# Regrouping the tokens that a two-layer mixture-of-experts kernel deals to its experts

**Profiler page.** One profiled execution on the slowest core, in us unless ns is written; L12 is line 12 of the kernel. 1 busy time (PEld: TensorE's weight loads), 2 busy tenths in 40 slices (PEclk: granted clock), 3 DMA queues, 4 the chain that ended last, 5 costly groups with the idle time before them and its releaser, 6 DMA issues. The chain is left out here.

```text
span 1233.4 us, 24642 instructions
## 1 busy us (share of the span) xinstructions
PE 1005.0 (81%) x6976; PEld 643.5 (52%) x6976; DVE 770.0 (62%) x3150; ACT 779.6 (63%) x1503; POOL 750.6 (61%) x777
## 2 busy tenths in 40 slices
PE   3438554599998999995788998899999999999884
PEld 2335322388886888882233444445556456655332
DVE  6999898311112355574789567887964358873765
ACT  3225332477776677783556666788778886777663
POOL 0077777777775677773577777772577047701773
PEclk9658677799999898996789998999999999999997
DMA  8879611377764887978222214443333346621332
GB/s 319 255 231 307 233 52 52 102 216 222 233 200 142 222 247 213 254 199 281 52 65 80 69 60 113 116 129 93 96 120 112 88 114 185 183 66 50 91 90 71
DMA packets 249870, 185.78 MB, mean 151 GB/s; under 512 B 37840, under 2 KB 231056, under 8 KB 249744
## 3 DMA queue, kind: packets, MB, share of 16 engines
q1 hardware_dynamic: 225168, 133.83, 36.3%
q0 software_dynamic: 24576, 50.38, 14.3%
HBM read 87.66 MB, written 96.47 MB: 149 GB/s over the span
## 5 line engine op out<-in xcount | busy, mean ns | idle before, releaser
L1400 POOL DMA_INDIRECT picked_rows<-slots_out,index x384 | 373.9, 974 | 256.2 <-issue 186.6
L1383 POOL DMA_INDIRECT slots_in<-xn,index x384 | 375.6, 978 | 210.5 <-issue 117.8
L944 ACT ACTIVATE work<-ps 128x1024 f32<-128x1024 f32 (+3 forms) x384 | 290.6, 811 | 61.0 <-PE ps L1604 58.5
L1504 PE MATMUL ps<-weights,xs_t 128*128 x1152 | 214.0, 327 | 5.8 <-issue 3.7
L1231 DVE SCALAR_TENSOR_TENSOR hid<-gate_t,ps 128x256 f32<-128x256 f32 x200 | 83.6, 420 | 185.3 <-ACT gate_t L855 178.7
L1504 PEld LDWEIGHTS ps<-weights,xs_t 128*128 128x128 f32 x1152 | 163.2, 194 | 48.5 <-issue 36.8
L1623 PE MATMUL ps<-work,values 128*9 128x512 f32 (+3 forms) x1536 | 168.4, 514 | 18.1 <-DVE work L1330 16.2
L1523 PE MATMUL ps<-weights,hid_t 64*128 (+1 forms) x1152 | 165.4, 285 | 5.9 <-ACT hid_t L870 3.7
L1523 PEld LDWEIGHTS ps<-weights,hid_t 64*128 64x128 f32 (+1 forms) x1152 | 140.3, 190 | 38.7 <-issue 34.5
L1330 DVE TENSOR_TENSOR work<-work,causal 128x512 f32<-128x512 f32 x128 | 88.1, 689 | 78.4 <-ACT work L944 77.8
L878 ACT ACTIVATE y_rows<-ps 128x512 f32<-128x512 f32 x152 | 90.9, 598 | 57.8 <-PE ps L1523 54.5
(11 more groups left out here) (160 smaller groups left out, 1356.2 us busy)
## 6 DMA issues: line engine op xcount, KB each, us to landing
slots_out<-y_rows SPq DMA_DIRECT2D x144, 256.0 KB
slots_in<-q_stack SPq DMA_DIRECT2D x24, 1024.0 KB, 7.4
xs_own<-slots_in SPq DMA_DIRECT2D x96, 256.0 KB
weights<-weights_dram SPq DMA_DIRECT2D x48, 128.0 KB
slots_in<-xn,index POOLq DMA_INDIRECT x384, 2.2
heads_out<-slots_in SPq DMA_DIRECT2D x24, 256.0 KB
hid<-slots_in SPq DMA_DIRECT2D x24, 256.0 KB
picked_rows<-slots_out,index POOLq DMA_INDIRECT x384
```

Of the source, the lines that this page charges most:

```text
L944: nc.scalar.activation(prob[:, s % 2, 2 * p:2 * p + 2, c0:CH], ps[:, u.bank:u.bank + 2, c0:CH], ACT.Exp, scale=HD ** -0.5).then_inc(draine ...
L1383: nc.gpsimd.indirect_dma_start(out=slots_in[layer][g], out_offset=bass.IndirectOffsetOnAxis(ap=index[layer][:, tile, k:k + 1], axis=0), in ...
L1400: nc.gpsimd.indirect_dma_start(out=to, out_offset=None, in_=slots_out[layer][g], in_offset=bass.IndirectOffsetOnAxis(ap=index[layer][:, ti ...
L1504: last = mm(ps[:, u.bank, j * wide:(j + 1) * wide], cols[:, (a * k + j) * P:(a * k + j + 1) * P], w, start=True, stop=True)
```

**Starting point.**

| | before |
|---|---|
| median of 3 runs | 1231.25 us (1230.71 to 1235.06) |
| profiled execution, its own time | 1235.2 us |
| span of the profiled execution | 1233.4 us |
| PE busy | 1005.0 us (81%) |
| DVE, ACT, POOL busy | 770.0 (62%), 779.6 (63%), 750.6 us (61%) |
| moved by DMA | 185.78 MB, mean 151 GB/s |

**Reference program.**

```python
# layer 0
xn = _layernorm(x, axis=-1)
s = _L0_attn_ref(xn, ...)            # lru, then a two-layer MLP with relu
g = _silu(_L0_ffn_ref(xn, ...))      # 64 experts, top 8, and a shared one
x = x + s * g
# layer 1
xn = _layernorm(x, axis=-1)
s = _L1_attn_ref(xn)                 # q = k = v = xn, causal, 16 heads
g = _silu(_L1_ffn_ref(xn, ...))      # 32 experts, top 4, and a shared one of width 512
x = x + s * g

# one mixture (layer 1)
scores = jax.nn.softmax(flat @ router_w.T + router_bias, axis=-1)
topk_scores, topk_idx = jax.lax.top_k(scores, TOPK)
h = silu(einsum('nd,ehd->neh', flat, gate_w)) * einsum('nd,ehd->neh', flat, up_w)
expert_out = einsum('neh,edh->ned', h, down_w)
sel = take_along_axis(expert_out, topk_idx[:, :, None], axis=1)
out = (sel * topk_scores[:, :, None]).sum(axis=1) + shared expert
```

**Patch.** The groups become 8, 12 and 12 tiles in layer 0 and 20 and 12 in layer 1. With the rule above layer 0 then has 128, 160 and 160 blocks (448 where it had 384) and layer 1 112 and 80 (192 as before). The last group of layer 0 uses the tanh form of silu, which the shared expert and layer 1 use already, so that the exponentials of attention, which wait for the last block of the other form on ACT, may begin before the last group is through. For layer 1 the weights of the shared expert are loaded ahead of those of the routed experts and have a semaphore of their own. At the start, the identity and the first tiles are loaded first, and the engines wait for the other constants only where they first need them. All due times are new. The first three of the four buffers for loaded quads of layer 0 are now memory of their own (one was part of another tile).

```diff
-GROUPS = (((0, 16), (16, 32)), ((0, 16), (16, 32)))
+GROUPS = (((0, 8), (8, 20), (20, 32)), ((0, 20), (20, 32)))
...
+LAST_SILU = group_end(0, len(GROUPS[0]) - 2)
...
 def tanh_quad(i):
-    return QUADS[i][0] == "shared" or QUADS[i][1] == 1
+    return QUADS[i][0] == "shared" or i > LAST_SILU
...
 # attention: what the first scores wait for
-                   ring("ACT", ("gu", LAST_L0, 0), c == 0), ...
+                   ring("ACT", ("gu", LAST_SILU, 0), c == 0), ...
...
 # shared expert of layer 1
-        pe(t, 0.5, ("sx", c), [("ACT", ("rows", "x1", c)), ("SP", ("weights1", 4))] + ...
+        pe(t, 0.5, ("sx", c), [("ACT", ("rows", "x1", c)), ("SP", ("weights1", 0))] + ...
...
-DUE_SHARE0 = 1040.2
-DUE_CLEAR = ((3.4, 7.8), (110.9, 40.4))
-DUE_ROUTE0 = (-39.3, -37.5, -20.1, -8.3, 9.8, 14.2, 17.8, 18.6)
-DUE = dict(weights0=73.2, weights0_each=16.7, shared0=132.7, lru=67.4, lru_each=15.1, lru_step=8.4, quads0=(90.2, 311.1),
-           gathers0=(414.3, 619.5), weights1=244.6, deal1=(769.6, 718.9), scatters1=(-33.2, 771.3), quads1=(770.6, 784.8),
-           attention=(468.4, 559.7, 639.9, 848.6), ...
+DUE_SHARE0 = 206
+DUE_CLEAR = ((3.4, -6.8), (79.3, 9.3), (99.7, -6.6))
+DUE_ROUTE0 = (-1.1, 1.5, 9.9, 11.6, 39.1, 41.2, 44.7, 46.6)
+DUE = dict(weights0=1.6, weights0_each=3.2, shared0=-331.8, lru=43.0, lru_each=23.1, lru_step=-0.4,
+           quads0=(28.2, 107.9, 277.2), gathers0=(433.2, 630.1), weights1=952.4, deal1=(673.1, 702.5),
+           scatters1=(249.8, 487.4), quads1=(751.0, 803.6), attention=(536.0, 163.4, 662.0, 820.3), ...
...
-        xs_own = sb("xs_own", [P, 2, QUAD, D])
+        xs_own = sb("xs_own", [P, 3, QUAD, D])
...
-            for c in range(2):
-                sp.dma_start(x_in[:, c, :, :], tile_rows(x, c * NT, NT)).then_inc(x_loaded[c], 16)
-            sp.dma_start(ident_sb[:, :], constants[:, C_ID:C_ID + P]).then_inc(s_const, 16)
+            sp.dma_start(x_in[:, 0, :, :], tile_rows(x, 0, NT)).then_inc(x_loaded[0], 16)
+            sp.dma_start(ident_sb[:, :], constants[:, C_ID:C_ID + P]).then_inc(s_ident, 16)
+            sp.dma_start(x_in[:, 1, :, :], tile_rows(x, NT, NT)).then_inc(x_loaded[1], 16)
+            sp.dma_start(small_sb[:, :], small).then_inc(s_const, 16)
             sp.dma_start(heads_out[:, :], constants[:, C_SEL:C_END]).then_inc(s_sel, 16)
...
 # weights of layer 1: the shared expert's first
-                    if j < 4:
-                        sp.dma_start(gu1..., weights1...[:, 8 * j:8 * j + 8, :]).then_inc(s_weights1, 16)
+                    if j == 0:
+                        sp.dma_start(shared1_w..., weights1...[:, M1:U1, :]).then_inc(s_shared1, 16)
                     else:
-                        sp.dma_start(shared1_w..., weights1...[:, M1:U1, :]).then_inc(s_weights1, 16)
+                        units = slice(8 * (j - 1), 8 * j)
+                        sp.dma_start(gu1..., weights1...[:, units, :]).then_inc(s_weights1, 16)
...
 # PE's program (ACT's and DVE's waits for constants move into their loops likewise)
-            pe.wait_ge(s_const, 16 * 7)
-            pe.wait_ge(masks_cast, 1)
+            pe.wait_ge(s_ident, 16)
...
+                if consts_due and kind != "xT":
+                    consts_due = False
+                    pe.wait_ge(s_const, 16 * 6)
```

More of the change, by code:

```diff
@@ L137, with __init__ @@
 class Piece:
-    def __init__(self, due, cost, entry, after, fills, drains):
+    def __init__(self, due, cost, entry, after, fills, drains, late):
         self.due, self.cost, self.entry, self.after, self.fills, self.drains = due, cost, entry, after, fills, drains
+        self.late = late
 class Use:
@@ L153, in pieces, with put @@
     table, latest = {}, {}
-    def put(engine, due, cost, entry, after=(), fills=(), drains=(), chain=None):
+    def put(engine, due, cost, entry, after=(), fills=(), drains=(), chain=None, late=0.0):
         chain = (engine, chain or entry[0])
@@ L158, in put @@
         latest[chain] = (engine, entry)
-        table[engine, entry] = Piece(due, cost, entry, follow + list(after), fills, drains)
+        table[engine, entry] = Piece(due, cost, entry, follow + list(after), fills, drains, late)
     def pe(due, cost, entry, after=(), fills=None):
@@ L171, in norm @@
             after = [("DVE", ("norm", which, c, len(NORM_PARTS) - 1))]
-        put("ACT", t, 1.15, ("rows", which, c), list(after) + list(full), chain=which)
+        put("ACT", t, 1.4, ("rows", which, c), list(after) + list(full), chain=which)
     def ring(engine, entry, old):
@@ L333, in attention @@
                 pe(t, 0.38 * width + 0.07, ("S", c, s), [(STACK_BY[g], ("stack", c, g, w)) for w in range(2)] +
-                   ring("ACT", ("gu", LAST_L0, 0), c == 0), [(("S", c, s, p), (2 * p, 2)) for p in range(2)])
+                   ring("ACT", ("gu", LAST_SILU, 0), c == 0), [(("S", c, s, p), (2 * p, 2)) for p in range(2)])
                 for p in range(2):
                     old = [("PE", ("PV", c, s - 2) if s >= 2 else ("PV", c - 1, last - 1 + s))] if s >= 2 or c else []
-                    first = [("DVE", ("z2T", CHUNKS - 1)), ("ACT", ("gu", LAST_L0, 0))] if c == 0 and s < 2 else []
+                    first = [("DVE", ("z2T", CHUNKS - 1)), ("ACT", ("gu", LAST_SILU, 0))] if c == 0 and s < 2 else []
                     put("ACT", t, 0.1 + 0.85 * width, ("S", c, s, p), [("PE", ("S", c, s))] + old + first, drains=[("S", c, s, p)])
@@ L355, in shared1 @@
         old = c > 0
-        pe(t, 0.5, ("sx", c), [("ACT", ("rows", "x1", c)), ("SP", ("weights1", 4))] + ring("SP", ("keep1", c - 1), old))
+        pe(t, 0.5, ("sx", c), [("ACT", ("rows", "x1", c)), ("SP", ("weights1", 0))] + ring("SP", ("keep1", c - 1), old))
         put("ACT", t, 0.5, ("sx", c), [("PE", ("sx", c))] + ring("SP", ("keep1", c - 1), old), drains=[("sx", c)])
@@ L388, in pieces @@
     for j in range(5):
-        put("SP", d["weights1"], 0.5, ("weights1", j), [("PE", ("dn", LAST_L0))])
+        put("SP", d["weights1"], 0.5, ("weights1", j), [("PE", ("dn", LAST_L0))], late=4 + 7 * j)
     for g, tiles in enumerate(GROUPS[1]):
@@ L400, in pieces @@
     return table
-DUE_SHARE0 = 1040.2
-DUE_CLEAR = ((3.4, 7.8), (110.9, 40.4))
-DUE_ROUTE0 = (-39.3, -37.5, -20.1, -8.3, 9.8, 14.2, 17.8, 18.6)
-DUE = dict(weights0=73.2, weights0_each=16.7, shared0=132.7, lru=67.4, lru_each=15.1, lru_step=8.4, quads0=(90.2, 311.1),
-           gathers0=(414.3, 619.5), weights1=244.6, deal1=(769.6, 718.9), scatters1=(-33.2, 771.3), quads1=(770.6, 784.8),
-           attention=(468.4, 559.7, 639.9, 848.6), shared1=(783.9, 792.3, 819.0, 824.4, 872.4, 883.6, 932.3, 950.6),
-           gathers1=(1024.2, 862.1), slot0=3.6, slot1=3.7, scores=37.0, shared1_step=1.2, shares1=298.6)
+DUE_SHARE0 = 206
[3 more added lines that the diff above has]
+           quads0=(28.2, 107.9, 277.2), gathers0=(433.2, 630.1), weights1=952.4, deal1=(673.1, 702.5),
+           scatters1=(249.8, 487.4), quads1=(751.0, 803.6), attention=(536.0, 163.4, 662.0, 820.3),
+           shared1=(744.0, 750.1, 812.5, 835.1, 851.6, 889.5, 954.4, 1005.3), gathers1=(1192.6, 1336.4), slot0=5.8,
+           slot1=1.6, scores=27.7, shared1_step=22.5, shares1=218.6)
 O_BANK, SINGLES = 7, (4, 5, 6)
@@ L477, in plan @@
                 until[engine] = now + piece.cost
-                seen = until[engine] + SEEN[engine]
+                seen = until[engine] + SEEN[engine] + piece.late
                 events.add(until[engine])
@@ L588, in two_layers @@
         count_i = sb("count_i", [P, E0], I)
-        blocks_f = sb("blocks_f", [P, E0])
+        blocks_f = count_i[:, :].bitcast(F)
         cum = sb("cum", [P, E0])
@@ L622, in two_layers @@
         heads_out = sb("heads_out", [P, CH])
-        xs = [xs_own[:, 0, :, :], xs_own[:, 1, :, :]]
-        xs += [half.rearrange("p (t d) -> p t d", t=QUAD) for half in (heads_out[:, :], hid[:, QUAD * P:2 * QUAD * P])]
+        xs = [xs_own[:, i, :, :] for i in range(3)] + [hid[:, QUAD * P:2 * QUAD * P].rearrange("p (t d) -> p t d", t=QUAD)]
         rden = sb("rden", [P, NT, 4])
@@ L640, in two_layers @@
         cleared = [sem(f"cleared{g}") for g in range(len(GROUPS[0]))]
-        s_const, s_sel, s_weights0, s_weights1 = map(sem, ("s_const", "s_sel", "s_weights0", "s_weights1"))
+        s_ident, s_const, s_sel, s_weights0, s_weights1, s_shared1 = map(
+            sem, "s_ident s_const s_sel s_weights0 s_weights1 s_shared1".split())
         masks_built, masks_cast, lam_exp, lam_done, sel_done, ones_set = map(
@@ L690, in _ @@
         def _(sp):
-            for c in range(2):
-                sp.dma_start(x_in[:, c, :, :], tile_rows(x, c * NT, NT)).then_inc(x_loaded[c], 16)
-            sp.dma_start(ident_sb[:, :], constants[:, C_ID:C_ID + P]).then_inc(s_const, 16)
+            sp.dma_start(x_in[:, 0, :, :], tile_rows(x, 0, NT)).then_inc(x_loaded[0], 16)
+            sp.dma_start(ident_sb[:, :], constants[:, C_ID:C_ID + P]).then_inc(s_ident, 16)
```

(52 more changed lines are left out.)

**Outcome.** New time over old: 0.9614, so faster.

The changed kernel took 1184.32 us (median of 3 runs, 1183.71 to 1186.18) where the kernel before took 1231.25 us. The ratio is 0.9614 with a 95% interval of 0.9589 to 0.9639, 47 us faster.

The account below looks back on a forecast made before the run. POOL's scatters, and behind them PE's blocks, were taken to pace layer 0, and mostly PE layer 1. From 1231 us, 34 for layer 0's earlier end and 14 for overlap and shorter end gave 1183 us, range 1150 to 1222.

Parts of the forecast that it names:

- The scatters start some 20 us sooner, near 43 us: Layer 0, POOL: halved routing ahead lets scatters start near 43 us instead of 62.9 and end near 372 instead of 392.
- The danger that clears and weights would keep the first scatter near 63 us: Layer 0's start: first scatter stays near 63 us, added blocks stay on PE's path, giving 1256 us; slower had chance 0.09.
- Layer 0's blocks end 34 us sooner, at 486 instead of 520 us: Layer 0's end, PE: last group has 40 quads, 114 us after the last scatter, instead of 48 in 137 us.
- The 46 us of added blocks fall into PE's idle time before 245 us: Layer 0, PE: 16 added quads cost 46 us but fall where PE waited for scattered rows before 245 us.
- The gathers follow the scatters directly: POOL, after layer 0's scatters: gathers no longer wait for the first group's stores, said to hold POOL 29.8 us.
- 14 us for the overlap and the shorter end: After layer 0's blocks: scores beside last blocks, and four fewer tiles in the last gathers (21 us off POOL), together 14 us.

**Why the time came out as predicted, and how far for the reason given.**

The forecast was 1183 us with a range of 1150 to 1222, and 1184.32 us was measured. That the total came so near is in part luck: 34 of the 48 us in the sum were credited to the smaller first group, and two parts of the change that made most of the gain were left out.

The main cause of the gain is the code apart from the groups, with an order of work that uses it: the loads and waits at the start, and the shared expert's weights of layer 1 loaded first. With all groups as before, the rest of the change kept and new due times (by which a planner orders the work) searched for it, the kernel took 1190.75 us, a ratio of 0.9652 (0.9625 to 0.9679) to the kernel before, which is 43 of the 47 us. On the kernel before, the start alone gave 0.9772 (0.9738 to 0.9805), the shared weights first alone 0.9805 (0.9773 to 0.9836), the overlap of scores with layer 0's last group alone 0.9944 (0.9920 to 0.9969), and new due times alone, which each of the three also had, 0.9961 (0.9942 to 0.9979). Less the due times' 0.4%, that is 1.9, 1.6 and 0.2%, and together with the due times 4.0%, near the 3.5% that all of them at once gave. For the shared weights the way is shown: the wait of PE for them, 13.5 us with new due times alone, went, and PE's idle time between 500 and 600 us fell by 12.3 us. For the start only the worth is shown.

- *The scatters start some 20 us sooner, near 43 us, as half as many tiles are routed ahead of them.* Right in direction, a little small: 62.9 to 36.4 us. With two groups in layer 0 and the new start it was 56.4 us, so about 6 us came from the start and 20 us from the smaller group. That this matters was shown directly: holding the first scatter back by 28 us, with nothing else changed, cost some 18 us at the end. The danger that clears and weights would keep the first scatter near 63 us did not come, though the clears were what it waited for last.
- *Layer 0's blocks end 34 us sooner, at 486 instead of 520 us.* The difference was near, 28.7 us, and both times were wrong: the last down matmul ended at 562.1 us before and 533.4 us after. The windows' row that ends at 520 us was read as the end of the blocks, and its 275 us as the time of all 96 quads (four blocks each), 2.86 us a quad. Only some 84 of them lie in it (670 of 768 gate and up matmuls). From the last scatter at 390.4 us to 562.1 us PE went through the last 50, 3.4 us each.
- *The 46 us of added blocks fall into PE's idle time before 245 us, and so cost nothing.* They did fill it: PE's idle time before 250 us went from 126.6 to 77.0 us. What failed is to credit the groups with the whole gain at the blocks' end. With two groups in layer 0, the rest of the change kept and an order searched for it, the kernel took 1187.85 us, 3.5 us from the change: PE was busy 35.0 us less and idle 36.1 us more, so against the changed kernel the added blocks cost what they saved. That is no general price of the groups. With layer 1 in 16 and 16 tiles and orders searched for both, three groups in layer 0 took 1162.36 us and two 1190.75 us: PE was busy 39.4 us longer and idle 73.5 us less. The regrouping was thus worth 3.5 us in one pair and 28 us in the other. The sum was over ends of stages on POOL's path; with PE at 81 to 88% of the span it had to be over PE's busy and idle time.
- *The gathers follow the scatters directly.* Right: they began at 367.6 instead of 406.8 us, 0.3 us behind the last scatter where POOL had stood 15.4 us. The wait of 29.8 us that was named for it lay elsewhere, at 984.7 us in layer 1.
- *14 us for the overlap and the shorter end.* The end behind layer 1's last block went from 103.2 to 87.0 us, 16 us. Four tiles fewer are gathered there, but that is not all of it: with 16 and 16 tiles and another order it was 94.6 us. The overlap was worth little: taken away, with due times to suit, the kernel took 1188.12 us (ratio 0.9661, 0.9606 to 0.9716).
- *Left out of the sum: the shared expert's weights.* The kernel before had the wait in its trace, 10.7 us of PE in one piece behind layer 0, for a load issued last of five that landed 24 us behind layer 0's last block. The order of loads at the start was left out likewise, apart from the scatters. In the changed kernel these omissions made up for what the groups did not bring.

What stays open: an order alone can move much, and the kernels with other groups, or with parts of the change left out or alone, have due times searched for them, while the changed kernel has those it came with. With layer 1 in 16 and 16 tiles the kernel took 1162.36 us, 22 us less than the change, and 28 us of PE's idle time went before 600 us, ahead of layer 1's blocks. No code was searched twice, and the new groups were not tried on the code of before. So neither the price of the 20 and 12 tiles, nor the worth of three groups in layer 0, nor the shares of the parts are settled to better than such a shift. The kernel with the start alone also has the planner's new cost for a pass of rows on ACT, which wasn't tried apart.

PE's clock is a part of the sum too. With the groups of before and orders searched for both, the granted clock from 500 to 600 us was 0.78 with the wait for the shared weights and 0.88 without it. One matmul form of the shared expert took 592 ns at the median and 1222 ns at most in the changed kernel, a factor near two, which fits the two levels, 2.4 and 1.2 GHz. The mean granted clock rose from 0.905 to 0.931 with the change. So idle time that goes away seems to give back busy time as well: the groups of PE's work that the blocks have no part in took 31 us less, while the blocks' own groups grew by 47 us, which is how 16 more quads raised PE's busy time by only 16.8 us. That the clock makes all of the 31 us was not tested apart. The Trainium skill, "TensorE: Matmul & The Clock Gate", under "What's actually happening", says that the throttled clock is the default and that activity releases it. In the kernel before, the trace agrees behind the first 20 us: the granted clock was 0.56 from 50 to 100 us, where PE was busy for 19.7 us, and 0.97 from 250 to 500 us, where it was busy 95%. In the first 20 us it doesn't, as the clock was 1.00 there with PE busy for 4.8 us.

**What to carry to other kernels.**

When one engine is busy for most of the span (PE 81 to 88% here), add up a change in that engine's busy and idle time, stretch by stretch, and not in the ends of stages: work that fills a hole is still work. Three groups in layer 0 put 35 to 39 us more work on PE; they took 36 us of its idle time away in one pair of kernels and 74 us in another, so the same regrouping was worth 3.5 or 28 us. Look through that engine's list of waits for single long ones (10.7 us here for weights that were loaded last); to load them first is cheap, and it alone was worth 1.6%. When a schedule is tuned, compare variants only with their schedules tuned alike, and see from the windows whether a difference lies where the changed part acts at all.

**What the runs showed of the hardware.**

The zeros for the slots of layer 0 and the first loads of blocks meet on SP's queue and on the DMA engines. SP's queue in the changed kernel (start, length, line, operation):

```profile
116.23 10.61 SPq L732 DMA_DIRECT2D slots_in<-q_stack  x3
127.02 1.19 SPq L727 DMA_DIRECT2D xs_own<-slots_in  x1
```

and PE at that time, with all engines' windows below it:

```profile
141.56 1.11 PE L1423 MATMUL ps<-ident_sb,xs_own 128*128 128x128 f32 x4 [15.12 <-DMA xs_own<-slots_in]
...
127.00:142.00 15.00, 0.44 (x2) 0.44 (x3) 5.51 (x23) 0.14 (x1) 11.39 (x12) 0.50 1.03 344
```

Three clears of 1 MB held SP's queue for 10.6 us ahead of the first load of a block. The last scatter of this group was issued at 117.3 us and a scatter took 2.2 us to land at the median, so the load, issued at 127.0 us, went out some 7 us after its rows were there. PE went on only at 141.6 us, when the load had landed, after 15.1 us without work. From 127 to 142 us the DMA share was 1.03 and the granted clock 0.50, the lower level. A clear took 10.4 us to land at the median, where it had taken 7.4 us in the kernel before. The clears were for the next groups, as the first scatters had waited for those of their own. The Trainium skill, "Trainium Kernel Development and Optimization", under "Key Constraints", says that DMAs from the queues of SP, ACT and POOL run on the same 16 DMA engines and interleave. The trace is in line with it: loads and clears of SP and scatters of POOL moved 344 GB/s together there, and the load that PE waited for was among them.
